# First attention with queries and keys in three bf16 parts, 72 rows a head, and values in column groups

## What was changed

Queries and keys, with features sorted by depth, are each split into three bf16 parts whose sum is the fp32 value. The parts are stored to DRAM and fetched back so that a head has 72 rows: 3 x 3 pairs of parts times 8 features; one bf16 product over these rows is one head's score. Four heads make a group (`c`, four a half). For each group the scores are made once with queries in rows, for the maxima ("scan"); the negated maxima are split into three bf16 parts and turned ("top"); then the scores are made again with keys in rows, and the maxima added by a product with `pick` ("weigh"), so that the exponentials come out already turned. The values, with a column of ones for the sums, are the stationary operand at 32-column positions, one for each head; the result is turned back and divided ("out"). A slot fills one of three PSUM banks. Loads for later sublayers are issued between slots, a few small loads move to ScalarE's queue, and ORDER is new.

```diff
+def slots0():
+    out = [("scan", 0, i) for i in range(6)] + [("top", 0, 0)]
+    for c in range(CHUNKS):
+        weigh, scan = [("weigh", c, i) for i in range(6)], [("scan", c + 1, i) for i in range(6 if c + 1 < CHUNKS else 0)]
+        out += weigh[0:2]
+        for i in range(4):
+            out += scan[i:i + 1] + [weigh[i + 2]]
+        out += scan[4:6]
+        if scan:
+            out.append(("top", c + 1, 0))
+        out.append(("out", c, 0))
+    return out
...
+            def load_chunk(u, c):
+                for dst, src in ((k_chunk(u, c), k_rows[u]), (q_chunk(u, c), q_rows[u])):
+                    sp.dma_start(dst[0:SPLIT, :, :], src.rearrange("j i d h t -> (j i d) h t")[:, HC4 * c:HC4 * (c + 1), :]).then_inc(S(f"ld{u}_{c % 2}"), 16)
+
+            def l0_attention(L, u):
+                yield
+                need(sp, "kp", u)
+                for i in range(3):
+                    sp.dma_start(k_rows[u][:, i].rearrange("j d h t -> (d h) j t"), parts0(u, 0)).then_inc(S(f"stored{u}"), 16)
+                yield
+                need(sp, "qp", u)
+                for j in range(3):
+                    sp.dma_start(q_rows[u][j].rearrange("i d h t -> (d h) i t"), parts0(u, 1)).then_inc(S(f"stored{u}"), 16)
+                yield
+                sp.wait_ge(S(f"stored{u}"), 96)
+                load_chunk(u, 0)
+                load_chunk(u, 1)
...
+            def att_scan(u, k, c, i):
...
+                for j, h in enumerate(heads):
+                    mm(o[:, j, :], q_chunk(u, c)[0:SPLIT, h, q0:q0 + P], k_chunk(u, c)[0:SPLIT, h, 256 * b:256 * b + n], j == 0, False)
+                mm(o[:, :, n - P:n], ident_b[:, :], causal_b[:, :, :].to_broadcast([P, len(heads), P]), False, True).then_inc(S(f"s_ps{u}"), 1)
...
+            def att_top(u, k, c):
+                pe.wait_ge(S(f"mp{u}"), c + 1)
+                for t in range(HT):
+                    last = mm(bank(u, k % 3)[0:3 * HC4, P * t:P * (t + 1)], mparts[:, u, t, :], ident_b[:, :])
...
+            def att_weigh(u, k, c, i):
...
+                for j, h in enumerate(heads):
+                    mm(o[:, j, :], k_chunk(u, c)[0:SPLIT, h, k0:k0 + P], q_chunk(u, c)[0:SPLIT, h, q0:q0 + n], j == 0, False)
+                    mm(o[:, j, :], pick[0:3 * HC4, h, :], tops(u)[0:3 * HC4, q0:q0 + n], False, False)
+                mm(o[:, :, 0:P], ident_b[:, :], causal_t[:, :, :].to_broadcast([P, len(heads), P]), False, True).then_inc(S(f"s_ps{u}"), 1)
...
+            def att_values(u, c, i):
...
+                for j, h in enumerate(heads):
+                    last = mm(bank(u, 3)[32 * h:32 * h + HD + 1, q0:q0 + n], values0[:, tok(t, u), HC4 * c + h, :],
+                              exps(u, 6 * c + i)[:, n * j:n * (j + 1)], g < 2, g == 2, tile_position=(0, 32 * h))
                 last.then_inc(S(f"pv{u}"), 1)
+
+            def att_out(u, k, c):
+                pe.wait_ge(S(f"sum{u}"), c + 1)
+                for t in range(HT):
+                    last = nc.tensor.transpose(bk(u, k % 3)[:, t, :], summed(u)[:, P * t:P * (t + 1)], ident[:, :])
...
-                    for j in range(2):
-                        last = nc.scalar.activation(probs(u, s)[:, n * j:n * (j + 1)], bank(u, s % 2)[:, n * j:n * (j + 1)], ACT.Exp,
-                                                    bias=nmx[:, u, 2 * (s % 2) + j:2 * (s % 2) + j + 1], scale=ATT,
-                                                    accum_out=rs16[:, tok(t, u), 2 * p + j:2 * p + j + 1])
+                        nc.scalar.activation(exps(u, n), bank(u, k % 3), ACT.Exp, scale=ATT).then_inc(S(f"ex{u}"), 1)
...
+                def split(which, src, name, done):
+                    parts = parts0(u, which)
+                    need(dve, name, u)
+                    step(tt(src, src, parts[:, 0, :], ALU.subtract))
+                    step(nc.vector.tensor_copy(parts[:, 1, :], src))
+                    made(tt(parts[:, 2, :], src, parts[:, 1, :], ALU.subtract), done, u)
...
+                    if what == "scan":
+                        dve.wait_ge(S(f"s_ps{u}"), k + 1)
+                        b, g = i // 3, i % 3 - 1
+                        to = m[:, 2 * b, :] if g < 0 else m[:, 2 * b + 1, 2 * g:2 * g + 2]
+                        last = nc.vector.tensor_reduce(to, bank(u, k % 3).rearrange("p (h k) -> p h k", h=4 if g < 0 else 2), AX, ALU.max)
+                        last.then_inc(S(f"red{u}"), 1)
+                        if i == 5:
+                            parts = [mparts[:, u, :, HC4 * j:HC4 * (j + 1)] for j in range(3)]
+                            dve.wait_ge(S(f"red{u}"), 6 * (c + 1))
+                            step(ts(parts[0], m, -1.0, None, ALU.mult))
+                            step(nc.vector.scalar_tensor_tensor(out=rest, in0=m, scalar=-1.0, in1=parts[0], op0=ALU.mult, op1=ALU.subtract))
+                            step(nc.vector.tensor_copy(parts[1], rest))
+                            tt(parts[2], rest, parts[1], ALU.subtract).then_inc(S(f"mp{u}"), 1)
```

More of the change, by code:

```diff
@@ L54 @@
 ATT = float(HD) ** -0.5
+HC4 = 4
+CHUNKS = HEADS // HC4
+SPLIT = 9 * HD
+def slots0():
[10 more added lines that the diff above has]
+    return out
+SLOTS0 = slots0()
+AT0 = {s: k for k, s in enumerate(SLOTS0)}
+HEAD0 = 4
+N0 = HEAD0 + len(SLOTS0) + 1
 ORDER = """
[L60 to L63, removed]
+0001011000000000100000000001101110010001000000111001110111000101100001001001101111101101100100001011
+0111101110101110111tt1t11101t110000001010110tt00010t0110110111tt10011t00t10t1111t1010101011000t01000
+11010001010000001f000100f0111101001010010111001f0100001011001001101011011011011010100011010101010101
+10101101101111011101010101011001100101000010111001001011101111110111111
 """
@@ L332, in load @@
                 sp.dma_start(dst, src).then_inc(S(what), 16)
[L334 to L337, removed]
+            for i, n in ((1, "Wk"), (0, "Wq")):
+                load(w_qkv[:, i, :], a["L0_xattn_" + n], "ld_qk")
+            load(half(X, 0), tokens(a["x"], 0), "ld_x0")
+            load(half(C, 0), tokens(a["ctx_1024"], 0), "ld_c0")
             for name, n in COLS:
@@ L349, in _ @@
[L349 to L355, removed]
@@ L363, in _ @@
-            sp.wait_ge(S("pool"), 6)
-            for u in range(2):
-                load(xs_rows[u].rearrange("(b p) d -> p b d", p=P), big2[:, 0:1, 0:P].to_broadcast([P, B0, P]), "zeroed")
+                o, src = rows_in[at:at + n, :], src.rearrange("(n p) -> n p", p=P)
+                if name in ("L0_xattn_bq", "L0_xattn_bk"):
+                    loaded["ld_cols"] = loaded.get("ld_cols", 0) + 16
+                    sp.dma_start(o.rearrange("n (d h) -> n d h", d=HD), src.rearrange("n (h d) -> n d h", d=HD),
+                                 allow_slow_non_contiguous=True).then_inc(S("ld_cols"), 16)
+                else:
+                    load(o, src, "ld_cols")
@@ new lines, in _ @@
+            for i, name in enumerate(ROWS):
+                load(rowv[:, i, :], a[name].rearrange("(o n) -> o n", o=1).to_broadcast([P, P]), "ld_rows0" if i < 2 else "ld_rows")
+            def load_chunk(u, c):
[14 more added lines that the diff above has]
+                load_chunk(u, 1)
+                yield
+                for k, (what, c, i) in enumerate(SLOTS0):
+                    if what == "weigh" and i == 5 and c + 2 < CHUNKS:
+                        sp.wait_ge(S(f"s_ps{u}"), k + 1)
+                        load_chunk(u, c + 2)
+                    if u == 0 and k % 4 == 0 and k // 4 < E0:
+                        e = k // 4
+                        load(w0g[:, e, :], a["L0_ffn_Wg"][e], f"ld_e0_{e}")
+                        load(w0u[:, e, :], a["L0_ffn_Wu"][e], f"ld_e0_{e}")
+                        load(w0d[:, e, 0:2, :], a["L0_ffn_Wd"][e, 0:2 * P, :].rearrange("(k p) d -> p k d", p=P), f"ld_e0_{e}")
+                        load(w0d[P - LAST0:P, e, 2, :], a["L0_ffn_Wd"][e, 2 * P:I0, :], f"ld_e0_{e}")
+                    if u == 0 and k == 2:
+                        load(w_r0[:, :], a["L0_ffn_Wr"], "ld_r")
+                    if u == 0 and k in (18, 22):
+                        v = (k - 18) // 4
+                        if v == 0:
+                            sp.wait_ge(S("pool"), 6)
+                        load(xs_rows[v].rearrange("(b p) d -> p b d", p=P), zeros.to_broadcast([P, B0, P]), "zeroed")
+                    if u == 0 and k == 36:
+                        load(w1n[:, 0, :, :], a["L1_ffn_shared_w1"].rearrange("(k p) d -> p k d", p=P), "ld_w1")
+                        load(w1n[:, 1:E1, :, :], a["L1_ffn_expert_w1"].rearrange("e (k p) d -> p e k d", p=P), "ld_w1")
+                    if u == 0 and k == 38:
+                        load(w_qv[:, :, :], a["L1_xattn_W_qv"].rearrange("(k p) d -> p k d", p=P), "ld_qv")
+                    if u == 0 and k == 40:
+                        load(w2n[:, 0, :], a["L1_ffn_shared_w2"], "ld_w2")
+                        load(w2n[:, 1:E1, :], a["L1_ffn_expert_w2"].rearrange("e d f -> d e f"), "ld_w2")
```

(183 more changed lines are left out.)

167 lines of the change are left out of this document (88 added, 79 removed).

## What the kernel has to compute

```python
q = jax.nn.relu(query @ Wq + bq)
k = jax.nn.relu(key @ Wk + bk)
v = jax.nn.relu(value @ Wv + bv)
qh = q.reshape(B, S, H, D)          # H = 16, D = 8
kh = k.reshape(B, S, H, D)
vh = v.reshape(B, S, H, D)
scores = jnp.einsum('bqhd,bkhd->bhqk', qh, kh) / jnp.sqrt(jnp.float32(D))
causal = jnp.tril(jnp.ones((S, S), jnp.bool_))
scores = jnp.where(causal[None, None], scores, jnp.float32(NEG))
probs = jax.nn.softmax(scores, axis=-1)
out = jnp.einsum('bhqk,bkhd->bqhd', probs, vh).reshape(B, S, H * D)
out = out + q
return _layer_norm(out, gamma, beta)
```

## Where the time went without the edit

| what | value |
|---|---|
| median of three runs | 606.93 us |
| the profiled execution: its time, its span | 604.85 us, 603.1 us |
| busy in the span: PE, PEld, DVE, ACT, POOL | 470.0, 406.8, 373.2, 230.7, 74.9 us |
| granted TensorE clock, mean | 0.852 |
| DMA: moved, mean rate | 40.21 MB, 67 GB/s |
| the mask products of the attention's steps: first, last start | 27.1 us, 164.1 us |
| PE busy from 105 to 120 us, DVE busy there | 11.24 us, 12.49 us |

### Profiler output for the unedited kernel

How to read it: one execution, slowest core, us unless ns; L and a number is a source line. 1 busy time by engine, 2 the same in 40 slices (tenths; PEclk the granted TensorE clock), 3 DMA queues, 4 the chain that set the end, 5 groups by cost and what they waited for, 6 DMA issues and landing times.

```text
span 603.1 us, 9084 instructions
## 1 busy us (share of the span) xinstructions
PE 470.0 (78%) x3045; PEld 406.8 (67%) x3045; DVE 373.2 (62%) x1207; ACT 230.7 (38%) x656; POOL 74.9 (12%) x101
## 2 busy tenths in 40 slices
PE   6499999787988899786699987685746735599890
PEld 4389999676787898775579766464534424488790
DVE  3587787857775346463666578698777776635211
ACT  2265555322233332122554644332712333076460
POOL 4000000000411400505100000001000010301122
PEclk9799999976667999986969999798796785698796
DMA  4886000000060473439030000000000000140532
GB/s 99 245 267 192 2 2 1 2 0 1 28 186 6 122 209 112 125 106 316 16 87 2 0 1 1 1 2 0 1 1 0 0 1 1 61 123 20 167 99 65
DMA packets 56659, 40.21 MB, mean 67 GB/s; under 512 B 4483, under 2 KB 53286, under 8 KB 56614
## 3 DMA queue, kind: packets, MB, share of 16 engines
q1 hardware_dynamic: 55078, 36.49, 20.7%
q0 software_dynamic: 1536, 3.15, 1.8%
HBM read 31.89 MB, written 7.73 MB: 66 GB/s over the span
## 4 chain that ended last, share of the span: by engine, by line
PE 42%; DVE 28%; issue 10%; POOL 7%; DMA 6%; SPq 3%; ACT 3%; POOLq 0%; DVEq 0%
PE ps L591 35%; PE ps L679 4%; POOL rstd L530 3%; SPq L332 2%; DVE xs L1298 2%; DVE X L1565 2%; DVE st L1319 2%; DVE XN L1303 2%; PE ps L633 1%; DMA big<-xs_rows 1%; DMA ys_rows<-big 1%; DMA rowv<-in_L_xattn_b 1%; DMA xs_rows<-XN,pos 1%; POOL qm L560 1%; POOL xs_rows L549 1%
## 5 line engine op out<-in xcount | busy, mean ns | idle before, releaser
L591 PE MATMUL ps<-FB,qm 128*128 128x256 f32 (+1 forms) x256 | 64.8, 381 | 7.7 <-DVE FD L1298 7.7
L530 POOL TENSOR_TENSOR rstd<-veps,neg_half 128x4 f32<-128x4 f32 x22 | 22.3, 1016 | 384.1 <-DVE veps L1302 335.7
L591 PEld LDWEIGHTS ps<-FC,big 128*128 128x128 f32 x420 | 58.8, 212 | 1.6 <-ACT big L1045 1.1
L1110 ACT ACTIVATE big<-ps,nmx 128x128 f32<-128x128 f32 (+1 forms) x88 | 36.3, 417 | 60.1 <-DVE nmx L1302 59.2
L591 PE MATMUL ps<-FC,big 128*128 128x8 f32 (+1 forms) x420 | 57.9, 260 | 0.9 <-ACT big L1045 0.8
L591 PEld LDWEIGHTS ps<-FB,qm 128*128 128x128 f32 x256 | 44.0, 215 | 10.9 <-issue 8.3
L1424 DVE TENSOR_REDUCE sc<-ps 128x2 f32<-128x256 f32 (+1 forms) x64 | 35.5, 555 | 24.8 <-PE ps L591 24.6
L591 PE MATMUL ps<-qm,w_big 128*128 128x128 f32 x344 | 48.2, 293 | 0.5 <-ACT big L1140 0.5
L591 PEld LDWEIGHTS ps<-qm,w_big 128*128 128x128 f32 x344 | 45.3, 209 | 1.1 <-ACT big L1140 0.7
L591 PEld LDWEIGHTS ps<-w2t,big 128*128 128x128 f32 x312 | 37.2, 192 | 4.8 <-ACT big L1161 1.9
L591 PE MATMUL ps<-w2t,big 128*128 128x128 f32 x312 | 38.5, 276 | 1.7 <-DVE X L1565 0.9
(11 more groups left out here) (321 smaller groups left out, 973.1 us busy)
## 6 DMA issues: line engine op xcount, KB each, us to landing
w_big<-in_L_ffn_W SPq DMA_DIRECT2D x16, 256.0 KB, 5.7
big<-xs_rows SPq DMA_DIRECT2D x12, 256.0 KB, 3.3
ys_rows<-big SPq DMA_DIRECT2D x12, 256.0 KB, 2.6
w12n<-in_L_ffn_W SPq DMA_DIRECT2D x9, 256.0 KB, 3.8
xs_rows<-big SPq DMA_DIRECT2D x2, 1024.0 KB, 10.3
w_big<-in_L_ffn_Wg SPq DMA_DIRECT2D x9, 176.0 KB, 3.2
w_big<-in_L_ffn_Wu SPq DMA_DIRECT2D x9, 176.0 KB, 3.3
w_big<-in_L_ffn_Wd SPq DMA_DIRECT2D x9, 128.0 KB, 3.3
```

What stands on the lines that cost most here:

```text
L530: nc.gpsimd.tensor_tensor(rstd[:, k, :], veps[:, k, :], neg_half[:, :], ALU.pow).then_inc(S("rstd"), 1)
L591: return nc.tensor.matmul(o, l, r, start=start, stop=stop)
L1110: last = nc.scalar.activation(probs(u, s)[:, n * j:n * (j + 1)], bank(u, s % 2)[:, n * j:n * (j + 1)], ACT.Exp, bias=nmx[:, u, 2 * (s % 2) ...
```

## Timing with the edit

Slower: a run takes 4.0% more time than it did.

| | before | after |
|---|---|---|
| median | 606.61 us (602.75 to 608.29, 4 runs) | 636.05 us (626.69 to 640.14, 4 runs) |
| ratio, 95% interval | | 1.0397 (1.0269 to 1.0525) |
| the profiled execution: time, span | 604.85 us, 603.1 us | 626.69 us, 625.0 us |
| mean granted clock in the span | 0.852 | 0.789 |
| mask products: first, last start | 27.1, 164.1 us | 31.2, 189.5 us |

The kernel became 4% slower. The page after: busy time, then TensorE's busy share and its granted clock in 40 slices, then groups of the new attention (busy us, mean ns of one).

What follows compares the result with a forecast made beforehand. The prediction took TensorE to bind the first attention. Minus 14 us from its products, minus 10 from stalls and waits and plus 8 from a later start summed to 16 us off, giving 591 us, range 568 to 613.

Steps and rivals of the forecast that it cites:

- TensorE binds the attention: First attention, both halves in it: TensorE busy 15 of 15 us, 1.87 us a step, about 120 us for 64.
- VectorE is nearly full: First attention before the change: VectorE nearly full beside TensorE; its 35.6 us of copies of turned probabilities go away.
- The products at the full clock, 99 to 113 us for the eight groups: New attention: scores, picks, masks, values and turning back take 12.4 to 14.1 us a group, eight times 99 to 113 us.
- Scores twice, picks and masks: One group of four heads, one half: these products together take 7.7 us.
- 135 ns for 256 bf16 columns and 85 ns for 128: Estimated engine time of one bf16 product in the attention, by its columns; 240 ns for 512.
- Values: One group's fp32 value products: 5.7 us one after another, or about 4 us if column groups overlap.
- 7 to 21 us off the path: Attention: the eight groups' 99 to 113 us set against 120 us before; minus 14 in the sum.
- The first scores at 34 us, 8 us later: Start: a 7.06 us wait goes, but parts are made, stored and fetched; scores at about 34 us against 26.1.
- Ten us from a lighter VectorE and ScalarE, from 105 to 165 us: Stretch from 105 to 165 us: some 10 us of stalls and ternary-weight waits go.
- The way to a slower kernel, 620 us: Column groups don't overlap, scores delayed to 45 us, maxima's round-trip waits at each group: about 620 us; slower 0.20.
- the 591 us: Whole kernel: the predicted time, range 568 to 613 us; faster 0.62, same 0.18, slower 0.20.

## Afterwards

### Why the prediction was wrong

**The outcome.** The change made the kernel 4% slower: 636.05 against 606.61 us in the medians, a ratio of 1.0397, for which the changed kernel took 630.1 us in the mean of two executions. The main cause is one small product that it adds. It brings the maxima into the scores with a product 12 rows deep, right after a score product of 72 rows, 128 times, and TensorE loses about 0.1 us each time that it goes from 72 rows to 12 or from 12 back to 72 or 128. Letting this product run over 72 rows, with zeros in the added ones, brought the kernel from 630.1 to 579.3 us; only the filling with zeros and a wait for it came with that. These 51 us come in two ways.

The first is the 256 delays, which come to 26 us (256 times 0.1). A run with the product over 64 rows had all of them and nearly the clock of the run over 72 rows (0.76 and 0.78 in the attention), and its attention took 27.7 us longer, 137.0 against 109.3 us.

The second is the clock. In the changed kernel TensorE was granted 0.50, its 1.2 GHz level, from its first scores at 31 us to 109 us and again from 140 us to the end of the attention at 190 us, though from 38 us to 109 us it was busy 70.7 of 71 us; with the 72-row product the clock was near 1.00 from 61 to 114 us. The same 64-row run, with the delays but a clock of 0.76 in place of 0.60, had its attention 21.3 us shorter than the changed kernel (137.0 against 158.3 us). The changed kernel's own rates agree: from 44 to 104 us, at 0.50, 38 mask products were made in 60 us, 1.58 us each; from 110 to 136 us, at 1.00, 23 in 26 us, 1.13 us each. By these rates about 128 us at the lower level cost about 36 us (128 times 0.45/1.58), which is an estimate; the run with 72 rows has part of that left, being at 0.50 until 61 us and from 130 to 150 us.

**TensorE binds the attention: right**, before and after. It is busy 15 of 15 us from 60 to 75 us in both, and the 37 us less work of VectorE bought nothing there while TensorE ran at half clock. "VectorE is nearly full" was not right: it was busy 11.30 of those 15 us.

**The products at the full clock, 99 to 113 us for the eight groups: right as a sum, by luck, through errors that cancel.** Scores twice, picks and masks were put at 7.7 us a group. From the starts at the full clock they take about 9.8 us with the 12-row picks (a slot of two heads 0.96 us, one of four 1.6 us) and about 6.5 us with 72-row ones (0.55 and 0.77 us). So the plain product was put too high: 135 ns for 256 bf16 columns and 85 ns for 128, estimates that no row gave, where the starts are 110 and 55 to 60 ns apart. The prediction compared lengths of records, 379 against 272 ns, and the 379 mixes 256 and 128 columns. Values were put at 4 to 5.7 us and take 2.8 us: four heads of 128 columns take 0.34 us to the next start, against 0.89 us with a full-width stationary operand, so the column positions do overlap, 2.6 times. The Trainium skill, page TensorE: Matmul & The Clock Gate, section "Measured speedup vs the span model", gives 2.38 times for three column tiles; the trace agrees in kind.

**The step that failed: "7 to 21 us off the path".** That was the saving forecast for the eight groups. It set products at the full clock, 99 to 113 us, against 120 us at the full clock. It assumed that the new mix would be granted the same clock as the old, and nothing in the argument asked this. From first to last mask product the kernel took 158.3 us at a mean clock of 0.60 instead of 137.0 us at 0.89, where at the full clock about 106 us of TensorE's work stood (13.2 us a group). It also priced each product alone, by columns, and put the order of unlike products at nothing: 256 changes of depth took 26 us of these 106. 12 and 64 rows among 72 show the delay, 72 and 128 rows show none. The Trainium skill, page TensorEngine Tiling (Array Packing), section "Key Properties", says that a change of tiling mode drains TensorE, and the list of modes above it goes from 128 rows to row tiles of 64 and 32 rows. The trace agrees: the delay begins between 72 and 64 rows.

**The first scores at 34 us, 8 us later: right in kind, too late.** They start at 30.79 us, 4.7 us later than before; storing and fetching the parts took 4.40 and 4.76 us on the chain.

**Ten us from a lighter VectorE and ScalarE, from 105 to 165 us: the stalls went, the time did not.** TensorE's idle time in that stretch fell from 11.6 us (busy 48.41 of 60) to 1.2 us (58.85 of 60), but the attention, which lasted to 190 instead of 164 us, filled it.

**The way to a slower kernel, 620 us, was the wrong one.** It named column groups that don't overlap, scores at 45 us and waits for the maxima. None of them came: the groups overlap, scores came at 31 us, and waits for the parts of the maxima total 2.4 us. With the 72-row product the kernel took 579.3 us, 5% below the kernel before, so the idea behind the change was sound and the 591 us were even too high for it.

**What stays open** is what raises the clock. The kernel before was at 1.00 some 6 us after its first score. The clock rose at about 109 us in the changed kernel and at 61 us with the 72-row product. It rose at 64 us with the product over 64 rows and at about 114 us with the 12-row products put behind the scores, both with delays, and at 42 us with full-width value products, delays and all. With both products over 128 rows it was at 1.00 from about 44 us. Fewer delays, wider products and deeper ones all go with an earlier rise, but the 64-row and full-width runs are single executions, the kernel with the 12-row products behind the scores took from 589.34 to 611.75 us in four executions and this is the slowest of them, and no run takes these apart from each other or from chance.

### What to carry to other kernels

Keep the operands of neighbouring products at like depth: where a product of at most 64 rows stands among products over 72 or more, pad it with zero rows, which cost no streaming (256 columns start 0.11 us apart at 72 and at 128 rows), or put such products together (16.6 us of the attention here, against 49 us by padding). Before counting on cheaper products, look at the granted clock and not only at the busy share: a TensorE that is busy 15 of 15 us can be at half speed. And price a stream of products by the distances between starts in a trace, not by the lengths of single records.

### What the runs showed of the hardware

- A product of 12 or 64 rows next to one of 72 or 128 starts or is followed about 0.1 us late (256 columns: 0.21 instead of 0.11 us; 128 columns: 0.16 instead of 0.06 us). The delay is about the same time at both clock levels (0.33 instead of 0.21 us at the lower one). Between 72 and 128 rows there is none.
- Going from a full-width product to the 9-column value products has such a delay too: a mask of 256 columns takes 0.20 us to the next start (122.21 to 122.41 us in the changed kernel), and 0.12 us before full-width value products (95.13 to 95.25 us in that run).
- The same mix of products, with TensorE busy 70.7 of 71 us and then 30.6 of 31 us, was granted 0.50 from 38 to 109 us and 1.00 from 109 to 140 us; then it was 0.50 again.
- Fp32 value products at four 32-column positions ran 2.6 times as fast as one after another (0.34 against 0.89 us for four heads of 128 columns); two at a time gained 1.6 times (0.53 us from 123.30 to 123.83 us for 256 columns a head, against 0.87 us).
